# Residual tiles loaded before the last blends, scale loads behind the first output round, and fifteen products ahead of the last transpose

**Trace summary.** One profiled execution on the slowest core, in us unless ns is written; L12 is line 12 of the kernel. 1 busy time (PEld: TensorE's weight loads), 2 busy tenths in 40 slices (PEclk: granted clock), 3 DMA queues, 4 the chain that ended last, 5 costly groups with the idle time before them and its releaser, 6 DMA issues.

```text
span 4802.4 us, 57442 instructions; the slowest of 8 cores (4788.3 to 4802.4 us)
## 1 busy us (share of the span) xinstructions
PE 4720.3 (98%) x23564; PEld 2226.7 (46%) x23564; DVE 1884.2 (39%) x2537; ACT 472.6 (10%) x661; POOL 344.5 (7%) x656
## 2 busy tenths in 40 slices
PE   5999999999999999999999999999999999999999
PEld 3555554444444444444444444444444444444444
DVE  6577774101333333333333333433433333333332
ACT  5444442000000000000000000000000000000000
POOL 0000000000000000000000000000000000000000
PEclk8999999999999999999999999999999999999999
DMA  8333334777545444445555554555558776677774
GB/s 252 62 54 54 54 54 79 158 161 161 98 79 84 81 79 83 83 80 90 93 92 90 95 88 88 95 89 87 94 101 200 160 158 144 129 155 158 157 151 89
DMA packets 178082, 523.10 MB, mean 109 GB/s; under 512 B 19744, under 2 KB 20000, under 8 KB 176416
## 3 DMA queue, kind: packets, MB, share of 16 engines
q0 software_dynamic: 93888, 339.78, 43.5%
q1 hardware_dynamic: 42768, 104.10, 6.9%
q10 hardware_dynamic: 41168, 75.55, 4.7%
HBM read 811.38 MB, written 47.71 MB: 179 GB/s over the span
## 4 chain that ended last, share of the span: by engine, by line
PE 97%; DMA 2%; DVE 1%; ACT 1%; issue 0%; ACTq 0%; SPq 0%; DVEq 0%
PE ps L994 49%; PE ps L911 32%; PE ps L570 9%; PE ps L745 2%; PE ps L714 2%; PE ps L511 1%; DMA xst<-xs 1%; DMA xo<-xs 1%; PE ps L824 1%; PE ps L1093 0%; DVE bst L413 0%; PE ps L803 0%; ACT xnb L437 0%; ACT xnt L470 0%; PE ps L460 0%
## 5 line engine op out<-in xcount | busy, mean ns | idle before, releaser
L994 PE MATMUL ps<-xnt,wr 128*128 128x512 bf16 x11008 | 2376.1, 379 | 0.0
L994 PEld LDWEIGHTS ps<-xnt,wr 128*128 128x128 bf16 x11008 | 1077.1, 98 | 1298.8
L343 DVE SCALAR_TENSOR_TENSOR wr<-wr,su 128x2048 bf16<-128x2048 int16 x344 | 765.6, 2284 | 39.7 <-DMA wr<-gqt 23.4
L343 DVE SCALAR_TENSOR_TENSOR wr<-wr,sdn 128x2048 bf16<-128x2048 int16 (+1 forms) x184 | 393.5, 2150 | 640.8 <-DMA wr<-dqt 640.8
L911 PE MATMUL ps<-wr,ya 128*128 128x512 bf16 x2048 | 556.9, 379 | 0.0
L911 PE MATMUL ps<-wr,yb 128*128 128x512 bf16 x1992 | 551.3, 379 | 0.0
L911 PE MATMUL ps<-wr,yc 128*128 128x512 bf16 x1384 | 524.5, 379 | 0.0
L570 PE MATMUL ps<-xnt,wr 128*128 128x512 bf16 x2048 | 462.6, 379 | 0.0
L1030 DVE TENSOR_TENSOR yt<-sg,ps 128x512 bf16<-128x512 f32 x108 | 74.2, 687 | 939.0 <-PE ps L994 939.0
L911 PE MATMUL ps<-wr,at 128*128 128x512 bf16 x1908 | 416.8, 382 | 11.3 <-DVE xo L891 11.3
L1015 ACT ACTIVATE sg<-ps 128x512 f32<-128x512 f32 x172 | 102.7, 597 | 2251.8 <-PE ps L994 2251.8
(11 more groups left out here) (61 smaller groups left out, 1445.3 us busy)
## 6 DMA issues: line engine op xcount, KB each, us to landing
wr<-gqt POOLq DMA_DIRECT2D x172, 512.0 KB, 5.6
wr<-uqt POOLq DMA_DIRECT2D x172, 512.0 KB, 5.6
wr<-dqt POOLq DMA_DIRECT2D x168, 512.0 KB, 7.1
yc<-ysp SPq DMA_DIRECT2D x176, 256.0 KB, 2.7
wr<-wqt POOLq DMA_DIRECT2D x64, 512.0 KB, 5.5
wr<-wot POOLq DMA_DIRECT2D x64, 512.0 KB, 7.1
xst<-xs SPq DMA_DIRECT2D x11, 2048.0 KB, 13.7
xo<-xs ACTq DMA_DIRECT2D x64, 256.0 KB, 11.3
```

What stands on the lines that cost most here:

```text
L343: return dve(lambda v: v.scalar_tensor_tensor(w3, w.bitcast(I16).rearrange("p (a c) -> p a c", c=c), -8.0, s3, ALU.add, ALU.mult), waits)
L994: ins = t.matmul(bank(b), wr[i % 8][:, k * 128:(k + 1) * 128], xnt[:, j * TOWN + ts * 512: j * TOWN + ts * 512 + 512], start=(j == 0), sto ...
```

**Timings so far.**

- times of 3 runs: 4802.66, 5383.31, 5536.31 us (median 5383.31)
- profiled execution, its own time: 4803.9 us
- span of its slowest core: 4802.4 us
- spans of the 8 cores: 4788.3 to 4802.4 us
- mean granted TensorE clock of the cores: 0.993 to 0.997
- TensorE busy: 4720.3 us (98%)
- VectorE, ScalarE, GpSimd busy: 1884.2, 472.6, 344.5 us
- gate and up matmuls (L994) on the chain that ended last: 49% of the span
- output and down matmuls (L911) on it: 32%
- loads `xo<-xs`, issue to landing, median: 11.3 us

**Computes.**

```python
xn = _layernorm(x)                                   # x: 8192 x 4096, f32
Q = (xn @ Wq.T)                                      # 32 heads of 128
K = xn @ Wk.T; V = xn @ Wv.T                         # one K and V head for all
# rotary embedding of Q and K, then windows of 512 tokens, every 256:
#   attn = sigmoid(Qw Kw^T * scale); attn /= attn.sum(-1); wout = attn @ Vw
#   the overlap of two windows is blended linearly
A = out @ Wo.T
# 4-bit weights: (q - 8) * s, one scale for each 128 input rows; inner size 11008
F = (silu(xn @ Wg) * (xn @ Wu)) @ Wd
x = x + A + F
```

**Change tried.** The eight residual tiles `xo` are laid where the first probability buffer `pt0` lies (six of them) and where `qr0` and `qr1` lie (two); `su` goes to the start of that region, `sdn` behind `xo6` and `xo7`, `sg`, two `yt` and two `yc` where `pt1` lies. The loads of `xo` for the first output round are issued on SyncE's queue when the last round of the head loop begins, and wait for the last reader of `pt0` and the last scores; before, they were issued on ScalarE's queue behind the last head. The loads of `su` and `sdn` are issued behind the first output round and wait for its last matmul. The products 28 to 30 of banks 0 to 4 (fifteen matmuls) run before the last transpose, and product 31 of these banks runs in the last step of the round, ahead of that of banks 5 to 7.

```diff
--- before.py
+++ after.py
@@ -176,6 +176,7 @@
     ident = sb("ident_sb", [128, 128], BF16, o); o += 256
     krt = sb("krt", [128, THALO], BF16, o); o += 3072
     vaug = sb("vaug", [128, 12 * VW], BF16, o); o += 3136
+    A_QR = o
     qr = [sb(f"qr{i}", [128, TOWN], BF16, o + 2048 * i) for i in range(3)]
     o += 6144
     rt1 = sb("rt1", [128, 512], F32, o); o += 2048
@@ -212,28 +213,29 @@
     p += 64
     assert p <= A_PT + 24576
 
-    f = A_R2
+
+    NXO = 8
+    xo = [sb(f"xo{i}", [128, 512], F32,
+             A_PT + 2048 * i if i < 6 else A_QR + 2048 * (i - 6))
+          for i in range(NXO)]
+    su = [sb(f"su{i}", [128, 1024], F32, A_R2 + 4096 * i) for i in range(2)]
+    f = A_QR + 4096
     sdn = [sb(f"sdn{i}", [128, 512], F32, f + 2048 * i) for i in range(3)]
     f += 2048 * 3
-    NXO = 8
-    xo = [sb(f"xo{i}", [128, 512], F32, f + 2048 * i) for i in range(NXO)]
-    f += 2048 * NXO
-    A_F = f
-    su = [sb(f"su{i}", [128, 1024], F32, f + 4096 * i) for i in range(2)]
-    f += 8192
-    sg = [sb(f"sg{i}", [128, TOWN], F32, f + 4096 * i) for i in range(2)]
-    f += 8192
+    assert A_R2 + 8192 + 2048 <= A_QR and f + 2048 <= A_PT
     NYT = 3
-    yt = [sb(f"yt{i}", [128, TOWN], BF16, f + 2048 * i) for i in range(NYT)]
-    f += 2048 * NYT
-    assert f <= 229344
-    A_YC0 = f
-    f += 2048
-    assert f <= 229344
+    f2 = A_PT + 12288
+    sg = [sb(f"sg{i}", [128, TOWN], F32, f2 + 4096 * i) for i in range(2)]
+    f2 += 8192
+    yt = [sb(f"yt{i}", [128, TOWN], BF16,
+             f2 + 2048 * i if i < 2 else f) for i in range(NYT)]
+    assert f2 + 4096 <= A_PT + 24576
 
     NYR = 7
-    yc = [sb(f"yc{i}", [128, TOWN], BF16, A_YC0 if i == 0
-             else A_F + 2048 * (i - 1)) for i in range(NYR)]
+    yc = [sb(f"yc{i}", [128, TOWN], BF16,
+             A_R2 + 8192 if i == 0 else
+             A_R2 + 2048 * (i - 1) if i < 5 else
+             A_PT + 12288 + 2048 * (i - 5)) for i in range(NYR)]
 
     st = contextlib.ExitStack()
     with st:
@@ -852,7 +854,22 @@
             fills[(NH, g)] = [(2 + g, 0, NFK * 3 // 4)] if g < 3 else [
                 (2 + n, NFK * 3 // 4, NFK) for n in range(3)]
 
+        xo_tok = {}
+        xo_landed = {}
+
+        def xo_load(src, hs, extra=(), eng="scalar"):
+
+            for tc in range(NTC):
+                xo_landed[tc] = dma(
+                    eng, xo[tc][:, :],
+                    src[tc][:, hs * 512:(hs + 1) * 512],
+                    xo_tok[tc] + list(extra), s_xo[tc])
+
         for h in range(NH + 1):
+            if h == NH:
+                xo_tok.update({tc: [av_tok[(NH - 2, 3)], sc_tok[(NH - 1, 3)]]
+                               for tc in range(NTC)})
+                xo_load(t_xs[2:10], 0, eng="sync")
             for g in range(4):
                 if h + 1 < NH and h == g == 0:
                     q_part(h + 1, g)
@@ -875,17 +892,6 @@
                      sg_tok[(NH - 1, 3)]]
 
 
-        xo_tok = [attn_done + [] for _ in range(NXO)]
-        xo_landed = {}
-
-        def xo_load(src, hs, extra=()):
-
-            for tc in range(NTC):
-                xo_landed[tc] = dma(
-                    "scalar", xo[tc][:, :],
-                    src[tc][:, hs * 512:(hs + 1) * 512],
-                    xo_tok[tc] + list(extra), s_xo[tc])
-
         def xo_evac(dst, hs):
             for tc in range(NTC):
                 t = dve(lambda v, tc=tc: v.tensor_tensor(
@@ -897,51 +903,57 @@
                                   xo[tc][:, :], [t], s_xo[tc])]
 
         pass_tok = {}
+        for tc in range(5):
+            o_fill(tc, NFK, NH - 1)
         av_tr(NH - 1, 3)
-        at_all = [at_ready[NH - 1]]
-
-        def pass_half(hs, i, ks, nk, lhs, lwaits, tcs=None):
-
-
-            for tc in range(NTC) if tcs is None else tcs:
+
+        def pass_half(hs, i, ks, nk, lhs, lwaits, tcs=range(NTC)):
+
+
+            for tc in tcs:
                 first, last = ks[0] == 0, ks[-1] == nk - 1
 
                 def mm(t, tc=tc):
-                    for n, k in enumerate(ks):
-                        ins = t.matmul(bank(tc), lhs(k, tc),
-                                       wr[i % 8][:, n * 512:(n + 1) * 512],
-                                       start=(k == 0), stop=(k == nk - 1))
+                    for k in ks:
+                        ins = t.matmul(
+                            bank(tc), lhs(k, tc),
+                            wr[i % 8][:, k % 4 * 512:k % 4 * 512 + 512],
+                            start=(k == 0), stop=(k == nk - 1))
                     return ins
                 t = pe(mm, [w_ready[i]] + lwaits
                        + (bank_free[tc] if first else []),
                        inc=last or tc == NTC - 1)
                 if last:
                     pass_tok[(hs, tc)] = t
-            w_release(i, t)
+            if tcs[-1] == NTC - 1:
+                w_release(i, t)
             return t
 
         r2_free = attn_done + [at_ready[NH - 1]]
-        xo_load(t_xs[2:10], 0, r2_free)
-        for g in range(2):
-            su_load(g, r2_free)
-        for seg in range(3):
-            sd_load(0, seg, r2_free)
+        def at_lhs(k, tc):
+            return at[:, k * TOWN + tc * 128:k * TOWN + tc * 128 + 128]
+
         for hs in range(NHS):
             for q in range(8):
                 i = H_O + hs * 8 + q
                 for d2 in range(4, 6):
                     dequant(i + d2)
-                lw = [at_ready[min(4 * q + 3, NH - 1)]] if hs == 0 else []
-                t_o = pass_half(
-                    hs, i, list(range(4 * q, 4 * q + 4)), NJ,
-                    lambda k, tc: at[:, k * TOWN + tc * 128:
-                                     k * TOWN + tc * 128 + 128], lw,
-                    range(5, NTC) if hs == 0 and 4 * q < NFK else None)
+                ks = list(range(4 * q, 4 * q + 4))
+                lw = [at_ready[ks[-1]]] if hs == 0 else []
+                if hs == 0 and q == 7:
+                    pass_half(hs, i, [NH - 1], NJ, at_lhs, lw, range(5))
+                t_o = pass_half(hs, i, ks, NJ, at_lhs, lw,
+                                range(5, NTC) if hs == 0 else range(NTC))
             xo_evac(t_xa, hs)
             if hs + 1 < NHS:
                 xo_load(t_xs[2:10], hs + 1)
+            if hs == 0:
+                for g in range(2):
+                    su_load(g, r2_free + [t_o])
+                for seg in range(3):
+                    sd_load(0, seg, r2_free + [t_o])
         o_read = t_o
-        xa_stored = [x for tk in xo_tok for x in tk]
+        xa_stored = [x for tk in xo_tok.values() for x in tk]
 
 
         y_tok = {}
@@ -1104,7 +1116,7 @@
             xo_evac(t_y, hs)
             if hs + 1 < NHS:
                 xo_load(t_xa, hs + 1)
-        P.op("sync", lambda sy: sy.nop(), [x for tk in xo_tok for x in tk])
+        P.op("sync", lambda sy: sy.nop(), [x for tk in xo_tok.values() for x in tk])
         P.run(nc)
 
     return nc
```

**Estimate beforehand.** The prediction took the kernel as bound by TensorE, busy in 4720 of 4802 us. Gains of 16 us (waits for additions and low clock) and 3 us (last transpose) made 19 of 4803 us: 4784 us, between 4766 and 4808 us.

**Outcome.** Run time stayed within half a per cent, down by 0.37%.

The ratio of the times, after to before, is 0.9963 with a 95% interval of [0.9946, 0.998]: 0.4% faster. The kernel before was measured again beside each set of experiments and took 4802.8 us there instead of 4804.0, so a difference between kernels of different sets is known to about 1 us.

A forecast was written before the change was run, and what follows sets the result against it.

The forecast's parts named there:

- for its own reasons: Case for the clock granted 0.50 and 0.65 at 840 to 860 us: if it still falls, 14 us gain is left.
- The eight loads land some 40 us before they are used, so the 11.3 us should go: First output round: residual loads moved into idle DMA time at 780 to 810 us end TensorE's four waits for additions, 11.3 us.
- 16 us for the banks, 3 us for the transpose: Gain terms: 78 matmuls missing from 830 to 860 us, waits and clock together, 16 us; last transpose's blend wait covered, 3 us.
- The low clock goes with the gaps: TensorE's clock, granted 0.50 and 0.65 between 840 and 860 us after the gaps, recovers once the 11.3 us of waits go.
- The weights of the second round may become the late ones, 4813 us: Slower case: second-round weights, sharing DMA engines with stores and next loads, come late, losing the gain and some 10 us more.

**Why the mechanism held, and which step of the prediction failed.**

**The outcome, and the step that failed.** Forecast were 4784 us, from 4766 to 4808 us, and no change beyond 2%. The profiled execution took 4785.89 us, and where all cores had their full clock the gain is 17 to 18 us where 19 were forecast. But the median of all nine executions is 5100.58 us, far outside the range. The step that failed is what the prediction allowed for the clock. It knew only the low clock that follows the gaps of TensorE, and for a clock that falls "for its own reasons" it took 5 us off the gain. In the execution of 5100.58 us cores 4 to 7 had a mean granted clock of 0.927 to 0.932 and spans of 5089.0 to 5099.0 us, while cores 0 to 3, at 0.994 to 0.999, had 4779.6 to 4783.2 us: some 315 us, a term that the sum put at nothing and the range at a few us, although two of the three times of before in hand (5383 and 5536 us, beside 4803) already had more of it. It is not the change: five of nine executions have it before and five of nine after, and that the two plain medians are 3% apart the other way is chance. Why the clock falls in one execution and not in the next stays open; no run shows it. The rest of this part is about executions without it.

**The main cause: loads piled up behind the last head.** Before, eight residual tiles (2 MB), scales (1.75 MB) and the next weights were all issued within 20 us of the last head, on DMA engines that were full from 810 us on and moved 194 to 243 GB/s. The additions of the first output round waited for the residual tiles and TensorE for the additions. Taking either set of loads out of the pile is enough: with the residual loads moved alone the kernel took 4791.2 us, with the scale loads moved alone 4791.5 (two executions only), with both moved and the products left where they were 4791.4, against 4802.8 for the kernel before. That is 11 to 12 of the 17 us; the rest comes with the fifteen products ahead of the last transpose.

**"The eight loads land some 40 us before they are used, so the 11.3 us should go."** Right: the wait is gone on all cores, and the loads are issued from 784 us on into DMA engines that had nothing to do, and are in by 793 us. What the prediction missed is that this isn't the only way to the gain. It named the scale loads as one more set that leaves the crowd and gave them no worth; with both sets and no products ahead it made no difference which of the two had moved. The scales' part shows in the 20 us from the first residual load: with both sets issued behind the last head a core got 1.16 MB of residual tiles on average, and 1.98 MB with the scales moved away.

**"16 us for the banks, 3 us for the transpose."** The sum was nearly right and both terms were off, in opposite directions, so that the nearness of 19 to 17 or 18 us is in part luck. The 16 us were read from the slowest core, and the waits for the additions differed from core to core (0.8 to 11.3 us); what the time gains is what it takes to bring the slowest of eight down to the next limit, and that was 11 to 12 us for the loads moved without the products. The 3.0 us wait for the blend was taken at its length. With the fifteen products alone put back behind the last transpose the kernel took 4791.4 us instead of 4786.1: 5.3 us, since the clock falls after this wait on some of the cores (the slowest was granted 0.83 in the 10 us behind it), where it had been 1.00 in the slice of core 7 that the prediction read. Terms read one after the other from one trace were added as if each stood for itself, but the first decides what the second is worth: with the pile of loads in place the products gained 0.3 us (4802.5 against 4802.8), as TensorE only came sooner to banks that were not free; with it gone they gain 5.3. The other way round, with the products ahead, moving the loads is worth 16.4 us (4802.5 against 4786.1), and 11.4 us without them. In that order the 16 us for the loads are right and the 3 us for the products (0.3 measured) are not; in no order do both hold.

**"The low clock goes with the gaps."** Right. Core 7 was granted 0.50 between 840 and 850 us, amid gaps of 2.2 to 3.6 us, and 1.00 in the whole stretch after. Its 11.3 us of waits had cost 16.0 us in matmuls not started from 830 to 870 us; the 4.7 us between go with the clock. The Trainium skill, page "TensorE: Matmul & The Clock Gate", section "What's actually happening", gives two levels, 1.2 and 2.4 GHz, chosen by how busy TensorE has been; it says too that the monitor's window isn't reset when a kernel starts, so that the moment of a switch varies. The levels agree with the trace, where 0.50 and 1.00 are granted in pure form. The second statement would fit what the kernel with the products put back shows, the same wait of 3.0 us with a fall of the clock on core 5 and without one on core 7, but no run here shows that it is the reason.

**"The weights of the second round may become the late ones, 4813 us."** That didn't come. After, the median from issue to landing of the output weights is 8.8 us instead of 7.1 over the kernel, and 10.7 us instead of 18.9 between 760 and 870 us. TensorE waits for no weight on any core. With the scale loads put back alone, so that they share the DMA engines too (4785.2 us), it doesn't either.

**What to carry to other kernels.**

Where loads pile up behind one event, list all that is issued there by when each is needed: taking out the one that nobody needs soon can be worth as much as issuing the urgent one early, and the two gains don't add. Filling one wait of the bottleneck engine paid here only once nothing later on its path was fixed by something else; so take away the last limit first, and cost the pair with one run for each corner. On several cores the time is that of the unlucky one, so read a wait on every core before it goes into a sum. And where the times in hand lie hundreds of us apart, a range drawn around one profiled execution leaves out the largest term.

**What the runs showed of the hardware.**

The same wait of 3.0 us in front of the same instructions was followed by a lower granted clock on some cores and by none on others in one execution (0.78 and 0.88 on core 5, 1.00 on core 7, in the kernel with the products put back), and their spans are 2.9 us apart. In the first 20 us of the pile of loads, with the DMA engines full, a third queue with 1.71 MB of scales took 0.82 MB from the residual tiles' queue and 0.38 MB from that of the weights; 0.50 MB was moved on top (means of eight cores, 4.26 MB against 3.76 MB). In the median execution of the changed kernel the four cores of one die had 0.927 to 0.932 of the full clock and took some 315 us longer than the other four, in the same program.
